# A state-space and mixture-of-experts layer on eight cores: output tiles taken from shared banks a slot later, fewer splits on VectorE

### Which function is being tuned?

```python
h = layernorm(x) * (1 + ca) + sa
x_ssm, x_gate = split(h @ W_in + b_in)
x_conv = silu(causal_conv(x_ssm) + conv_b)
B, C = split(x_conv @ W_bc + b_bc)
dt = softplus(x_conv @ W_dt + b_dt)
for t in range(T):                        # 256 channels, 16 states each
    hs = hs * exp(dt[t] * A) + dt[t] * x_conv[t] * B[t]
    y[t] = (hs * C[t]).sum(states) + x_conv[t] * D
x = x + ga * layernorm((y * silu(x_gate)) @ W_out + b_out + h) # with ln_g, ln_b
h = layernorm(x) * (1 + cb) + sb
xn = layernorm(h)                         # with its own ln_g, ln_b
abel = gelu(xn @ aw1 + ab1) @ aw2 + ab2   # hidden size 1024
w = softmax over the top 2 of 6 logits of xn @ gate_w + gate_b
moe = sum_e w[e] * (gelu(xn @ ew1[e] + eb1[e]) @ ew2[e] + eb2[e])  # hidden size 512
nonabel = moe @ expm(g0) @ expm(g1) @ expm(g2) @ expm(g3)
gate = sigmoid(concat(abel, nonabel) @ gc_w + gc_b)
x = x + gb * (h + abel * (1 - gate) + nonabel * gate)
```

### What was edited?

- The two output tiles of one expert share one bank, `ep[e % 2]`, in its halves; VectorE takes both once the second is done, and TensorE writes a bank again once the expert two before has been taken. The takes stand at the end of the next slot.
- In the first three chunks VectorE makes 4 splits of 16 where it made 8; GpSimd makes 12. The last chunk keeps 8. A split on VectorE now stands between the two scans of the next slot, behind the layer-norm pieces of that place.
- Router parts 0 and 1, the mix, the gate and the last small matmuls move one slot or one place later; ScalarE's exponential of the logits moves to the end of the slot before.
- VectorE makes the last chunk's last sum into `y` and its product with the gate (`last_sum`), and the last chunk's two result operations in `mix`, which GpSimd made.
- In the back part GpSimd's second addition moves from the 14th to the 15th slot.

```diff
@@ -42,7 +42,7 @@
     PIECES = 2 * NJ
     STEPS = NS * NC
     FFN0 = 6
-    SLOT0, SLOT1 = -NS, NS * (NC + 1) + FFN0 + 5
+    SLOT0, SLOT1 = -NS, NS * (NC + 1) + FFN0 + 6
     assert KD == 2 and NT == 2 and NS == 16 and ME == 4 and MA == 8 and NC == 4 and NROT == 4 and NE == 6
 
     ctx = ExitStack()
@@ -207,8 +207,8 @@
                      (s0 + 6, AMID, "logits", c, s_rt, 5 * c + 1), (s0 + 11, EARLY, "wt", c, s_wt, c + 1),
                      (s0 + 11, AMID, "n", c, s_na, c + 1)]
             s0 = NS * (c + 2) + FFN0
-            MISC += [(s0, LATE, "turn", c, s_nt, c + 1), (s0 + 1, AMID, "r0", c, s_nr, 2 * c + 1),
-                     (s0 + 1, LATE, "r1", c, s_nr, 2 * c + 2)]
+            MISC += [(s0 + 1, AMID, "turn", c, s_nt, c + 1), (s0 + 2, EARLY, "r0", c, s_nr, 2 * c + 1),
+                     (s0 + 2, AMID, "r1", c, s_nr, 2 * c + 2)]
         MISC.sort(key=lambda use: use[:2])
 
         def misc_uses(slot, place):
@@ -275,8 +275,15 @@
             e = q - 6 if q < 8 else q - 10
             return [(NT + NT * e + t, t) for t in range(NT)]
 
+        def out_tile(o):
+
+            if o < NT:
+                return ep[o][:, 0:D1]
+            e, t = divmod(o - NT, NT)
+            return ep[e % 2][:, t * D:(t + 1) * D]
+
         def low_by_v(m, p):
-            return p % 2 == 1 if m == NC - 1 else p >= PAIRS // 2
+            return p % 2 == 1 and (m == NC - 1 or p >= PAIRS // 2)
 
         def lows(m, p, by_v):
             return sum(low_by_v(c, g) == by_v for c in range(m + 1) for g in range(PAIRS if c < m else p))
@@ -518,9 +525,10 @@
                 if n == 13 and ff is not None:
                     rstd(mv_f, rs_f, s_f_stat, 4 * ff + 4, s_f_rstd, 2 * ff)
                 if n == 0 and b is not None:
-                    g.wait_ge(s_sg, b + 1)
-                    g.wait_ge(s_y, NS * (b + 1))
-                    G.tensor_tensor(sg[:], sg[:], y[:, b % 2, :, :], ALU.mult).then_inc(s_y2, 1)
+                    if b < NC - 1:
+                        g.wait_ge(s_sg, b + 1)
+                        g.wait_ge(s_y, NS * (b + 1))
+                        G.tensor_tensor(sg[:], sg[:], y[:, b % 2, :, :], ALU.mult).then_inc(s_y2, 1)
                 if n == 1 and b is not None:
 
                     g.wait_ge(s_row_v, N_ROW)
@@ -534,7 +542,7 @@
                 j = hidden_at(m, q)
                 if j is not None and not low_by_v(m, 2 * j):
                     hidden_low(m, 2 * j)
-                if sc is not None:
+                if sc is not None and slot < STEPS - 1:
                     i = NS * sc + n
                     g.wait_ge(s_hc, i + 1)
                     if n == 0:
@@ -564,9 +572,10 @@
                 if n == 14 and b is not None:
                     g.wait_ge(s_b_hat, NT * b + 2)
                     G.tensor_tensor(res[:], res[:], row(4), ALU.mult).then_inc(s_base, 1)
+                if n == 15 and b is not None:
                     g.wait_ge(s_base, 2 * b + 1)
                     G.tensor_tensor(xr[:, b, :, :], xr[:, b, :, :], res[:], ALU.add).then_inc(s_base, 1)
-                if z is not None and q == 4:
+                if z is not None and q == 5 and z < NC - 1:
                     g.wait_ge(s_mix, 3 * z + 3)
                     G.tensor_tensor(nr[z % 2][:, :, 0:D], nr[z % 2][:, :, 0:D], row(4), ALU.mult).then_inc(s_fin, 1)
                     g.wait_ge(s_fin, 2 * z + 1)
@@ -756,10 +765,11 @@
                 abel = o < NT
                 j0, nk, t = (0, MA, o) if abel else (2 + (o - NT) // NT, ME, (o - NT) % NT)
                 hi_w, lo_w, w0, cols = (wah, wal, 0, D1) if abel else (weh, wel, ME * j0 - MA, D)
-                bank = ep[o % 2][:, 0:cols]
+                bank = out_tile(o)
                 hs = lambda w, kk: w[:, (j0 + kk // ME) % 4, kk % ME, t * P:(t + 1) * P]
                 if part != 1:
-                    wait(pe, s_eo_ev, NOUT * m + o - 1)
+
+                    wait(pe, s_eo_ev, NOUT * m + ((-2, 0)[o] if abel else 1 + (o - NT) // NT if o < NT + 4 else o - t - 2))
                     if m == 0 and t == 0:
                         pe.wait_ge(s_hi, pieces_to(1, j0 + nk // ME - 1))
                         wait_low_pieces(pe, pieces_to(1, j0 + nk // ME - 1))
@@ -1005,9 +1015,6 @@
                 n, f, sc, b, m, q, z = at(slot)
                 j = hidden_at(m, q)
                 smalls(slot, EARLY)
-                if m is not None and q == 4:
-                    act.wait_ge(s_rt, 5 * m + 4)
-                    A(wE[:], lg[:], ACT.Exp).then_inc(s_rexp, 1)
                 if n == 4 and f is not None and f > 0:
                     tap(2, sg)
                 if n == 5 and f is not None and f > 0:
@@ -1036,13 +1043,16 @@
                     A(th[:], sg[:], ACT.Tanh).then_inc(s_gth, 1)
                 if j is not None:
                     gelus(m, j, 1)
-                if z is not None and q == 2:
+                if z is not None and q == 3:
                     act.wait_ge(s_zs, z + 1)
                     A(gt[:], zs[:], ACT.Tanh, scale=0.5, bias=gcb_half[:]).then_inc(s_gth4, 1)
                 smalls(slot, LATE)
 
                 if m is not None and q == 3 or q == 11 and m is not None and slot < STEPS:
                     load_table(ACT.Exp)
+                if m is not None and q == 3:
+                    act.wait_ge(s_rt, 5 * m + 4)
+                    A(wE[:], lg[:], ACT.Exp).then_inc(s_rexp, 1)
                 if slot >= NS and n in (5, 13) and not (n == 13 and m is None) and slot != STEPS + 5 and slot < SLOT1 - 8:
                     load_table(ACT.Gelu)
                 setup(slot)
@@ -1247,10 +1257,10 @@
                                  ALU.subtract).then_inc(s_hlo_v, 1)
 
             def take(m, o):
-                v.wait_ge(s_eo, NOUT * m + o + 1)
+                v.wait_ge(s_eo, NOUT * m + (o + 1 if o < NT else o + NT - o % NT))
                 if o < NT:
                     wait(v, s_mix, 3 * m)
-                    V_.scalar_tensor_tensor(ab[:, o, :], ep[o % 2][:, 0:D1], 1.0 / WS, ab2_bc[:], ALU.mult, ALU.add)\
+                    V_.scalar_tensor_tensor(ab[:, o, :], out_tile(o), 1.0 / WS, ab2_bc[:], ALU.mult, ALU.add)\
                         .then_inc(s_eo_ev, 1)
                 else:
                     e, t = divmod(o - NT, NT)
@@ -1259,26 +1269,31 @@
                         v.wait_ge(s_w, 3 * m + 3)
                     else:
                         v.wait_ge(s_eo_ev, NOUT * m + o - NT + 1)
-                    V_.scalar_tensor_tensor(na[:, t, :], ep[o % 2][:, 0:D], wE[:, t, e:e + 1], na[:, t, :], ALU.mult, ALU.add)\
+                    V_.scalar_tensor_tensor(na[:, t, :], out_tile(o), wE[:, t, e:e + 1], na[:, t, :], ALU.mult, ALU.add)\
                         .then_inc(s_eo_ev, 1)
 
-            def feed_forward_before(slot):
+            def take_outputs(slot):
 
                 _, _, _, _, m, q, _ = at(slot - 1)
                 for o, half in outputs_at(m, q):
-                    if half != 0:
-                        take(m, o)
+                    take(m, o)
+
+            def low_before(slot):
+
+                _, _, _, _, m, q, _ = at(slot - 1)
                 j = hidden_at(m, q)
                 if j is not None and low_by_v(m, 2 * j + 1):
                     hidden_low(m, 2 * j + 1)
 
-            def feed_forward_after(m, q):
-                j = hidden_at(m, q)
-                if j is not None and low_by_v(m, 2 * j):
-                    hidden_low(m, 2 * j)
-                for o, half in outputs_at(m, q):
-                    if half == 0:
-                        take(m, o)
+            def last_sum():
+
+                v.wait_ge(s_hc, STEPS)
+                v.wait_ge(s_y, STEPS - 1)
+                v.wait_ge(s_sg, NC)
+                last_y = y[:, (NC - 1) % 2, :, :]
+                V_.tensor_tensor(last_y, last_y, product(STEPS - 1), ALU.add).then_inc(s_y, 1)
+                v.wait_ge(s_y, STEPS)
+                V_.tensor_tensor(sg[:], sg[:], last_y, ALU.mult).then_inc(s_y2, 1)
 
             def router(m, part):
                 if part == 0:
@@ -1329,6 +1344,13 @@
                 for t in range(NT):
                     V_.scalar_tensor_tensor(r[:, t, 0:D], r[:, t, 0:D], gt[:, t, :], ab[:, t, 0:D], ALU.mult, ALU.add)\
                         .then_inc(s_mix, 1)
+                if z == NC - 1:
+                    v.wait_ge(s_base, 2 * z + 2)
+                    v.wait_ge(s_mix, 3 * z + 3)
+                    V_.tensor_tensor(r[:, :, 0:D], r[:, :, 0:D], rows[:, 4:5, :].to_broadcast([P, NT, D]), ALU.mult)\
+                        .then_inc(s_fin, 1)
+                    v.wait_ge(s_fin, 2 * z + 1)
+                    V_.tensor_tensor(r[:, :, 0:D], xr[:, z, :, :], r[:, :, 0:D], ALU.add).then_inc(s_fin, 1)
 
             def step(g, between):
                 c, n = divmod(g, NS)
@@ -1354,18 +1376,24 @@
             for slot in range(SLOT0, SLOT1):
                 n, f, sc, b, m, q, z = at(slot)
                 ff = chunk(slot // NS + 2)
```

(18 more changed lines are left out.)

### What does the profiler show before the change?

How to read it: one execution, slowest core, us unless ns; L and a number is a source line. 1 busy time by engine, 2 the same in 40 slices (tenths; PEclk the granted TensorE clock), 3 DMA queues, 4 the chain that set the end, 5 groups by cost and what they waited for, 6 DMA issues and landing times. The chain is left out here.

```text
span 503.3 us, 7292 instructions; the slowest of 8 cores (488.2 to 503.3 us)
## 1 busy us (share of the span) xinstructions
PE 386.3 (77%) x2416; PEld 303.8 (60%) x2416; DVE 357.9 (71%) x627; ACT 305.8 (61%) x704; POOL 237.0 (47%) x221
## 2 busy tenths in 40 slices
PE   3289939598887868876777987666896978698992
PEld 3158727387766657665555866554683756576781
DVE  2167999644787869799888999979797696534331
ACT  1246747689986677985746898481483381284721
POOL 2023263762797448557455684833276261123401
PEclk9997877567888679998887899899696798999997
DMA  6882121221220000000000000000000000000000
GB/s 176 228 204 44 43 83 38 89 83 44 83 85 0 0 2 1 1 0 1 3 1 1 1 22 2 0 1 1 1 1 22 1 1 0 1 2 22 0 2 21
DMA packets 21825, 16.52 MB, mean 33 GB/s; under 512 B 9622, under 2 KB 18972, under 8 KB 21788
## 3 DMA queue, kind: packets, MB, share of 16 engines
q1 hardware_dynamic: 19340, 13.96, 10.0%
q10 hardware_dynamic: 2448, 2.10, 1.4%
HBM read 15.00 MB, written 1.05 MB: 32 GB/s over the span
## 5 line engine op out<-in xcount | busy, mean ns | idle before, releaser
L544 POOL TENSOR_TENSOR y<-y,ring 128x512 f32<-128x512 f32 x64 | 85.8, 1341 | 61.6 <-DVE ring L1352 61.5
L750 PE MATMUL hp<-xn,w1h 128*128 128x256 f16 x512 | 93.0, 293 | 10.6 <-issue 7.4
L1000 ACT ACTIVATE full<-hp,b 128x256 f32<-128x256 f32 x128 | 61.6, 481 | 56.1 <-PE hp L750 54.1
L1346 DVE TENSOR_TENSOR_SCAN ring<-ring,state,u_bank 128x256 f32<-128x256 f32 x96 | 67.8, 735 | 4.7 <-issue 0.4
L750 PEld LDWEIGHTS hp<-xn,w1h 128*128 128x128 f16 x512 | 51.3, 105 | 26.1 <-issue 8.5
L487 POOL TENSOR_TENSOR hid<-full,hid 128x512 f16<-128x512 f32 x32 | 38.1, 1195 | 61.4 <-ACT hid L1001 61.4
L1001 ACT ACTIVATE hid<-hp,b 128x256 f16<-128x256 f32 x128 | 61.9, 484 | 0.0
L1340 DVE TENSOR_TENSOR u_bank<-dtx,bc_bank 128x512 f32<-128x512 f32 x64 | 43.9, 687 | 20.1 <-PE bc_bank L635 20.1
L901 ACT ACTIVATE ring<-dts,neg_a 128x256 f32<-128x256 f32 x128 | 54.9, 497 | 1.6
L750 PE MATMUL hp<-xn,w1l 128*128 128x256 f16 x256 | 52.9, 291 | 0.0
L770 PE MATMUL ep<-weh,hid 128*128 128x256 f16 x192 | 49.1, 292 | 4.0 <-DVE na L1262 4.0
(11 more groups left out here) (239 smaller groups left out, 825.9 us busy)
## 6 DMA issues: line engine op xcount, KB each, us to landing
stg<-in_L_ffn_ew_dram SPq DMA_DIRECT2D x12, 512.0 KB, 3.6
stg<-in_L_ffn_aw_dram SPq DMA_DIRECT2D x4, 512.0 KB, 7.1
xr<-in_L_attn_x_dram SPq DMA_DIRECT2D x4, 256.0 KB, 7.2
ring<-in_L_wmod_dram SPq DMA_DIRECT2D x1, 1024.0 KB, 9.6
out_dram<-nr SPq DMA_DIRECT2D x4, 256.0 KB, 2.1
ring<-in_L_wmod_dram SPq DMA_DIRECT2D x1, 512.0 KB, 6.3
ring<-in_L_attn_W_in_dram SPq DMA_DIRECT2D x1, 512.0 KB, 7.1
hid<-in_L_ffn_gens_dram ACTq DMA_DIRECT2D x2, 256.0 KB, 8.3
```

Source lines behind the costliest of these rows:

```text
L544: G.tensor_tensor(y[:, sc % 2, :, :], y[:, sc % 2, :, :], product(i), ALU.add).then_inc(s_y, 1)
L750: last = M(o, wpart[:, k, ms], xpart[:, k, :], start=(i == 0), stop=(i == 5))
L1000: A(full[:, p % FULL, tile, :], src, ACT.Gelu, bias=b1[:, h:h + 1], scale=1.0 / WS)
L1346: V_.tensor_tensor_scan(p[:, k, :], p[:, k, :], u_bank[:, k * CH:(k + 1) * CH], 0.0 if c == 0 else state[:, n, k:k + 1], ALU.mult, ALU.add ...
```

### How long did it take before?

| | before |
|---|---|
| median of 3 runs | 503.24 us (503.24 to 509.93) |
| the profiled execution: its time, span of the slowest core | 504.9 us, 503.3 us |
| spans of the eight cores | 488.2 to 503.3 us |
| busy: PE, DVE, ACT, POOL | 386.3, 357.9, 305.8, 237.0 us |
| the same as shares of the span | 77%, 71%, 61%, 47% |
| last scan of the trace starts | 410.0 us |

### Faster or slower?

Run time went down by 4.7%.

The changed kernel takes 480.56 us (median of 4 runs, 478.85 to 487.88) where the kernel before took 503.99 us beside it: a ratio of 0.9527, 95% interval 0.9462 to 0.9593, or 23.8 us less. In some executions one die is held at a lower granted clock and takes longer; ratios and savings compare only the others, and so differ a little from the medians. The profiled execution took 480.8 us; its slowest core, number 5, has a span of 479.2 us at a granted clock of 0.863.

What follows compares the result with a forecast made beforehand. The prediction took VectorE to bound the scan: 27 us off it, counted as 16 us, plus some 6 us behind the scan, so 503 less 22 is 481. It predicted 482 us, range 470 to 496.

Steps and rivals of the forecast that it cites:

- VectorE as the limit: Scan: VectorE sets the pace, busy 71.6 of 80 us; TensorE, busy 61.9 us, has slack.
- The splits: First three chunks: 12 splits leave VectorE for GpSimd, which has room; about 14 us off VectorE.
- The waits: Scan: VectorE's waits of 8.0 us for the router's logits and 4.9 us for output tiles go.
- The discount: Scan: of 27 us off VectorE only six tenths, 16 us, count, since TensorE and ScalarE come next.
- The tail: Behind the scan, one chain: last sum and product, residual order and result operations save some 6 us in all.
- the last chunk's residual comes ahead of a split that waits for a gelu: Behind the scan: VectorE's next work stood 4.41 us behind that split; with the new order some 4 us go.
- The last sum and its product with the gate: Behind the scan: moved from GpSimd (1.64 and 1.53 us) to VectorE, about 0.7 us each, 1.8 us less.
- The two result operations on VectorE: End of the kernel: they give about 1 us; taking both halves together gives half of it back.
- The way it might have ended slower: Scan: GpSimd's splits hold up sums and scan, 1.2 us in each of 12 slots, 515 us; slower: chance 0.03.

### Why was the prediction right in its time and wrong in several of its terms?

The forecast was 482 us, range 470 to 496, and 480.56 us were measured. That the sum came so close is luck in part: it took too much time off VectorE and then discounted it for a reason that did not hold.

**Main cause.** VectorE sets the pace of the scan, and the kernel lost time where VectorE's in-order list stood in front of things that TensorE and ScalarE hadn't made. The new places of the splits and of the takes of output tiles removed a large part of those waits; the splits moved to GpSimd paid only behind that. With everything but the new division of the splits the kernel was 15.1 us faster (ratio 0.9701); with the division alone it wasn't faster at all (0.9991); in the whole change (0.9527) the division was worth the remaining 8.8 us. On the slowest core, between the first step with feed-forward and the last scan product, 231.7 us became 210.3 us: VectorE's waits fell from 27.0 to 10.3 us, its busy time from 198.0 to 193.4 us. In the medians of the eight cores, 222.3 and 210.0 us, the two are nearly equal: waits 19.6 to 12.0 us, busy time 196.5 to 189.8 us. A faster TensorE is not the reason: its mean granted clock over this stretch was 0.91 in the medians before and 0.87 after.

**VectorE as the limit.** That VectorE and not TensorE paces the scan was right. TensorE's wait for VectorE's product fell from 29.8 to 15.2 us, and TensorE did 487 matmuls where it did 432 in the 80 us from 220 us on.

**The splits.** The forecast took 12 splits at 1.18 us each off VectorE and summed them as 14 us that simply go. This is the step that failed, twice. In size: the third chunk's feed-forward reaches behind the last scan product, so only nine of the twelve stood ahead of it, 18 splits on VectorE before and 9 after. Their time there fell from 18 to 10.5 us in the medians, and VectorE's busy time by 6.7 us, 4.6 us on the slowest cores. In kind: with the division alone, VectorE's busy time fell by 6.3 us in the medians and its waits rose by 11.9 us, mostly at a split that waits for a gelu. The new place and the division together gave only 2.1 us more than the place alone, which is within the noise; with the later takes beside them it was 9.7 us more. Freed time paid once both the splits and the takes had moved.

**The waits.** The forecast let 13 us of waits go, 8.0 us for the router's logits and 4.9 us for an output tile. On the slowest core this was too small: 16.7 us went, among them the split's wait for a gelu and the expert tiles, which weren't counted. In the medians it was too large: 7.6 us went. The logits' wait, 8.0 us, was 2.1 us after, but this wasn't net: VectorE waited 6.2 us for ScalarE at the router's weights, 3.5 us before. In the medians of the cores the slot where the second chunk's router started before fell from 8.5 to 4.6 us, and the one four slots later, which now also holds the mix, rose from 4.9 to 10.9 us. With router and mix at their old slots and the division, place and takes of the change, the scan stretch took 210.8 us, with them moved 210.0 us.

**The discount.** The forecast counted six tenths of 27 us, 16 us, for the scan stretch, because TensorE and ScalarE would come next. The stretch lost 21.4 us on the slowest cores and 12.3 us in the medians. The reason for the discount is not what the traces show: what VectorE lost in waits and busy time, 21.3 us on the slowest cores and 14.3 us in the medians, turned up almost whole. ScalarE did come next, at the router's exponential, but that wait is counted in these sums. The discount made up for terms that were too large, and that is the lucky part.

**The tail.** The forecast was 6 us less behind the scan; it was 7.1 us in the medians (92.3 to 85.2 us) and 3.7 us from slowest core to slowest core. Its terms:

- That the last chunk's residual comes ahead of a split that waits for a gelu, 4 us, was right in mechanism: the residual started 11.2 us behind the last product before and 5.6 us after. With nothing but the new place of the split it started after 6.1 us.
- The last sum and its product with the gate were to take 0.7 us each on VectorE, 1.8 us less than on GpSimd. They took 1.38 and 1.53 us, beside a 1.26 us addition and a 1.60 us split on GpSimd (the rows below), and ended 3.0 us behind the last product, 3.4 us before: 0.4 us, not 1.8. The price was right where GpSimd was idle: with everything but the new division of the splits, two cores had GpSimd idle and took 0.69 us for each; the other six took 1.49 us for the sum, beside a GpSimd addition, and 0.69 us for the product behind it. What they gave lies elsewhere. With the division, place and takes but the sum left on GpSimd, they ended 5.3 us behind the last product, because a split stood ahead of the sum there.
- The two result operations on VectorE were to give 1 us, half of it lost again because both halves are taken together. They gave 1.1 us: from the end of the mix to the end of the second operation it took 2.6 us before and 1.5 us after. From the end of the mix to the kernel's end it is 6.3 and 4.4 us in the medians; the other 0.8 us come behind the second operation and were not taken apart.

GpSimd beside the last sum, slowest core after:

```profile
390.62 1.26 POOL L577 TENSOR_TENSOR xr<-xr,res 128x512 f32<-128x512 f32 x1
391.84 1.60 POOL L494 TENSOR_TENSOR hid<-full,hid 128x512 f16<-128x512 f32 x1
```

The result operations on VectorE after, and on GpSimd before, on the slowest cores:

```profile
474.96 0.69 DVE L1350 TENSOR_TENSOR nr<-nr,rows 128x512 f32<-128x512 f32 x1
475.69 0.69 DVE L1353 TENSOR_TENSOR nr<-xr,nr 128x512 f32<-128x512 f32 x1
```

```profile
497.35 1.26 POOL L571 TENSOR_TENSOR nr<-nr,rows 128x512 f32<-128x512 f32 x1 [16.46 <-DVE nr L1330]
498.69 1.18 POOL L573 TENSOR_TENSOR nr<-xr,nr 128x512 f32<-128x512 f32 x1
```

**The way it might have ended slower.** Splits on GpSimd were to hold up the running sums and through them the scan, to 515 us. (1.2 us in each of 12 slots are 14.4 us, so that 503 us would have become 518.) This did not come, but it has a trace: with the division alone the last sum's product came 1.7 us later and the last chunk's residual 1.5 us later, the tail grew by 3.2 us, and that kernel ended even. In the change VectorE makes the last sum, and no split on GpSimd stands ahead of it.

One thing stays open. The parts besides division, place and takes are worth 0.9621 less 0.9527 of the time, 4.7 us, and the intervals of the two ratios allow anything from 0.5 to 9 us. In the profiled medians the tail with them is 8.3 us shorter. Of these, 3.4 us are the residual's earlier start and 1.1 us the result; 3.8 us lie between the residual and the router's weights, where without those parts TensorE's mean granted clock over the first 45 us of the tail was 0.89 on all eight cores, and with them 1.00 on seven of eight. Whether the earlier last sum brought the higher clock was not measured by a run of its own. What a lower clock costs there is shown by the eighth core. In the profiled execution of the change seven cores end between 466.7 and 474.6 us and one at 479.2 us. Between the last product and the router's weights that core took 44.1 us at granted clocks of 0.96 and 0.88, the others 41.1 us; the second row of each pair below is where it lost its 3 us (core 5, then core 6, whose clock stayed at full). All eight cores have a wait of 2.1 us of TensorE that ends 21.8 us behind the last product, and on this one alone the clock went to half right after it, for 6.8 us. The measured time is that of the slowest core, which is one reason why 8.3 us of tail are not 8.3 us of time.

The two pairs of rows, time from the last product on:

```profile
391.00:415.40 24.40, 19.63 (x159) 15.82 (x157) 17.36 (x38) 7.21 (x18) 7.89 (x10) 0.96 0.00 1
415.40:435.10 19.70, 17.56 (x129) 14.35 (x127) 6.62 (x18) 15.13 (x39) 4.61 (x4) 0.88 0.00 1
```

```profile
382.90:407.30 24.40, 19.55 (x168) 16.18 (x166) 17.40 (x38) 8.03 (x21) 7.84 (x10) 1.00 0.00 1
407.30:424.00 16.70, 14.46 (x120) 11.90 (x117) 5.64 (x18) 14.19 (x37) 4.62 (x4) 1.00 0.01 1
```

How the 4.7 us split between the last sum, the result and the later router was not measured by runs of their own either.

### What carries over to other kernels?

Work taken off a busy in-order engine can turn into waiting if the next thing in its list isn't ready, as it did here with the splits alone; list its waits first and move the operations that wait behind ones that don't, then move the work. Parts of such a change don't add: measure a part both alone and by leaving it out of the whole, since one that gave nothing alone was worth 8.8 us at the end. When two engines share a job, look at what stands ahead of the last, serial use of each. And before a stage's times are compared between two runs, look at the granted clock of that stage.

### What was unexpected?

VectorE's time for one and the same instruction differs with what GpSimd does beside it, and the profile counts this as busy time. The split's shortest run before was 679 ns, its longest 1758 ns; the multiply of the same size that reads PSUM stayed between 679 and 698 ns in all 64 steps. The forms of both lines, kernel before:

```profile
L1246 DVE TENSOR_TENSOR hid<-full,hid x32: 679/693/1758, 225.2 to 481.1; 128x512 f16<-128x512 f32 x32
...
L1340 DVE TENSOR_TENSOR u_bank<-dtx,bc_bank x64: 679/685/698, 54.9 to 408.5; 128x512 f32<-128x512 f32 x64
```

The Trainium skill, "SBUF — State Buffer", section "Who interferes with whom", says that a VectorE instruction with two SBUF inputs contends with a GpSimd instruction that reads SBUF, and that one with at most one SBUF input outside VectorE's 2-port modes doesn't. These two lines agree: the split reads two SBUF tiles, the multiply one and a PSUM bank. So does the last sum, which reads two SBUF tiles and took 0.69 us with GpSimd idle and 1.49 us beside a GpSimd addition in one and the same kernel.

The mix of the second chunk shows the price. Before it ran beside back-to-back work on GpSimd; after it ran while GpSimd was idle. The same instructions on the slowest cores, before and after:

```profile
374.53 1.30 DVE L1324 TENSOR_TENSOR nr<-nr,ab 128x512 f32<-128x512 f32 x1
375.75 1.12 DVE L1326 TENSOR_SCALAR gt<-gt 128x2 f32<-128x2 f32 x1
376.91 2.74 DVE L1330 SCALAR_TENSOR_TENSOR nr<-nr,gt,ab 128x256 f32<-128x256 f32 x2
```

```profile
370.45 0.68 DVE L1339 TENSOR_TENSOR nr<-nr,ab 128x512 f32<-128x512 f32 x1
371.06 0.15 DVE L1341 TENSOR_SCALAR gt<-gt 128x2 f32<-128x2 f32 x1
371.25 0.88 DVE L1345 SCALAR_TENSOR_TENSOR nr<-nr,gt,ab 128x256 f32<-128x256 f32 x2
```

5.04 us from the first start to the next step's multiply (374.53 to 379.57 us) became 1.60 us (370.45 to 372.05 us). The 128x2 instruction among them reads one SBUF tile and stretched too, from 0.15 to 1.12 us; by which port is not shown here. This also is a small part of why the 12 moved splits freed less of VectorE than 14 us: over the whole kernel on the slowest cores the 20 that stay have a mean of 1064 ns where the 32 had 1008 ns, and the splits together take 11.0 us less.
